# An AdaLN mixing layer with a routed one-bit FFN: both channel scales from two-part float32r sums of 32 rows, the out scale of a batch made in one place

## The chip, the cores and the metric

The kernel runs on one core of one Trainium2 chip. The metric is the device time of one execution in microseconds (us), the median over runs. A core has TensorE (PE; its weight loads are shown apart as PEld), VectorE (DVE), ScalarE (ACT), GpSimd (POOL) and SyncE (SP, which here only issues DMAs). Each works through its own list of instructions in order, and the lists meet at semaphores only.

## What is computed

The input `x` has 32 batches of 128 rows by 2048 columns. The reference, cut to what matters:

```python
h   = gelu(cond @ W0 + b0);  h = gelu(h @ W1 + b1)
att = softmax(h @ W2 + b2)                        # 32 x 8
y   = einsum('boi,bih->boh', einsum('bk,koi->boi', att, weight), x) + (att @ bias_k)[:, :, None]
routing   = softmax(y @ gate_w.T)                 # per row of y, 8 experts
in_scale  = routing @ in_channel_scale            # per row, 2048 columns
out_scale = routing @ out_channel_scale           # per row, 2048 columns
out = x + (y * in_scale) @ sign(ffn_weight).T * out_scale + ffn_bias
```

The large product is 128 x 2048 by 2048 x 2048 for each batch. The two scales are sums over only 8 experts.

## The kernel before

The signs of the weight stay in SBUF for all batches. A batch's scaled input `z = y * in_scale` is split into a high and a low float32r half (`halves`), and both are multiplied with the signs. `steps` runs one `step` per batch `b`. On TensorE a step is a list of 128 matmuls, `m` = 0 to 127 (`main`, L504): four blocks `n` of 512 output columns, in each 16 chunks `k` of the contraction, each with its high and its low half. Into that list the preparation of the next batch `q = b + 1` is woven at fixed places: the bias product after `m` = 0, the 16 chunks of `y` from `m` = 4 on (`y_chunk`, L415, two records each), the gate products at 44 (`gate_chunks`, L427, 16 products in four groups of 32 array columns), their fold at 48, the transpose of the routing at 66 (`route_transpose`, L439), and the in scale at 76 (`in_scale_chunk`, L448, 16 matmuls).

The scales are kept exact by cutting. Routing and scales are each cut into three bfloat16 parts, so that a sum over 8 experts becomes one over R = 72 rows (3 x 3 x 8). The weights of that sum, `stack`, are laid out at the start: POOL makes the three parts (L273 to L283), and SP copies them with nine DMAs into their rows (L229), after a wait for POOL and before it issues the rest of the weight pieces `w_loaded`. The out scale is made block by block: at each block's start TensorE writes 128 x 512 into `scale_bank` (`out_scale_block`, L456), ScalarE copies it to `out_scale` (L341) once VectorE has finished with the block before, and VectorE multiplies the block's result with it (`finish`, L602) and adds x and bias (L606).

ScalarE's list holds, in the start and in batch 0, also the signs: 32 pieces (L311), each after the DMA of its weight piece. What stands behind a piece in that list waits for it. VectorE's list has `y_sum` (L558), `routing` (L575 to L591), `mix` (the mixing matrix of the batch after next, L532 to L549), `z_product` (L569) and `low` (L564).

PSUM has eight banks: two for `main`, four for `ring` (the chunks of `y`, then the in scale), `scale_bank` and `small`.

Of the kernel before, what the change touches and what calls it, by code (L numbers as in the profile page):

```python
# [16 lines left out]
PARTS = 3  # L33
# [5 lines left out]
def adaln_ffn(nc, x, mlp, mixT, ffn_wT, ffn_bias, gate_scales, out):  # L39
# [6 lines left out]
    R = PARTS * PARTS * E  # L46
    SC = 2
    SPB = NC // SC
    HH = P // E
    MM = 2 * NC  # L50
    assert T == P and HH == NC and H == NB * NW and NG == NB and B % 2 == 0
# [7 lines left out]
    SCALE_AT = 76  # L59

    with ExitStack() as ctx:
# [17 lines left out]
        out_scale = sb("out_scale", [P, NW])  # L79
        bias_rows = sb("bias_rows", [P, NB * NW])  # L80
        stack = sb("stack", [R, HH, 2, P], BF16)
# [18 lines left out]
        rest = sb("rest", [P, 2, E])  # L100
        parts = sb("parts", [P, PARTS, PARTS, E], BF16)
        routeT = [sb(f"routeT{i}", [R, T], BF16) for i in range(2)]
        ones = sb("ones", [P, P])
        unit32 = sb("unit32", [32, 32])
        unit = sb("unit", [P, P], BF16)
        h1 = sb("h1", [P, B])
# [9 lines left out]
        gate_scales_in = sb("gate_scales_in", [P, 3 * P])  # L116
        cut_in = gate_scales_in[:, P:3 * P].rearrange("p (s f) -> p s f", s=2)

        att_wide = results[0][0:B, 0:B * E].rearrange("b (c e) -> b c e", e=E)
        cut_rest = results[1][:, 0:2 * P].rearrange("p (s f) -> p s f", s=2)  # L120
        cuts = out_scale[:, 0:PARTS * P].bitcast(BF16).rearrange("p (j s f) -> p j s f", j=PARTS, s=2)

# [3 lines left out]
        scale_bank = bank("scale_bank")  # L126
# [4 lines left out]
        routeT_ps = small[0:R, 3 * T + T // 2:4 * T].bitcast(BF16)  # L131
# [4 lines left out]
        gates_in = sem("gates_in")  # L136
        bias_in = sem("bias_in")
# [4 lines left out]
        cut_steps = sem("cut_steps")  # L142
        stacked = sem("stacked")
        gate_ready = sem("gate_ready")
# [35 lines left out]
        CONSTANTS = 6 + 2 + GC  # L180
# [27 lines left out]
        def _(sp):  # L208
# [3 lines left out]
            sp.dma_start(gate_scales_in[:, :], gate_scales).then_inc(gates_in, DMA)  # L212
            sp.dma_start(mix_w[:, :, :], mixT).then_inc(mixes_in, DMA)
            for u in range(NB * NG):
# [7 lines left out]
                if u == W_AHEAD - 1:  # L222


                    sp.wait_ge(cut_steps, 5)
                    for j in range(PARTS):
                        for i in range(PARTS):
                            row = (PARTS * j + i) * E
                            sp.dma_start(stack[row:row + E, :, :, :].rearrange("e h s f -> e h (s f)"),  # L229
                                         cuts[:, j, :, :].rearrange("p s f -> p (s f)")).then_inc(stacked, DMA)  # L230
# [23 lines left out]
        def _(pool):  # L254
# [10 lines left out]
            for quarter in range(GC):  # L265
# [5 lines left out]
            pool.wait_ge(gates_in, DMA)  # L271
            nc.gpsimd.tensor_copy(gate[:, 0:NC * E], gate_scales_in[:, 0:P]).then_inc(gate_ready, 1)
            nc.gpsimd.tensor_copy(cuts[:, 0, :, :], cut_in[:, :, :]).then_inc(cut_steps, 1)  # L273
            pool.wait_ge(cut_steps, 1)
            nc.gpsimd.tensor_tensor(cut_rest[:, :, :], cut_in[:, :, :], cuts[:, 0, :, :],
                                    ALU.subtract).then_inc(cut_steps, 1)
            pool.wait_ge(cut_steps, 2)
            nc.gpsimd.tensor_copy(cuts[:, 1, :, :], cut_rest[:, :, :]).then_inc(cut_steps, 1)
            pool.wait_ge(cut_steps, 3)
            nc.gpsimd.tensor_tensor(cut_rest[:, :, :], cut_rest[:, :, :], cuts[:, 1, :, :],  # L280
                                    ALU.subtract).then_inc(cut_steps, 1)
            pool.wait_ge(cut_steps, 4)
            nc.gpsimd.tensor_copy(cuts[:, 2, :, :], cut_rest[:, :, :]).then_inc(cut_steps, 1)  # L283
# [18 lines left out]
        def _(act):  # L302
# [24 lines left out]
            def route_exps(q):  # L327
                act.wait_ge(route_steps, 7 * q + 1)
                nc.scalar.activation(exps[:, :], route_logits, ACT.Exp, bias=top[:, :],
                                     accum_out=total[:, :]).then_inc(route_exp, 1)  # L330
# [5 lines left out]
            def keep_out_scale(b, n, first=False):  # L336
                act.wait_ge(out_scale_mm, NB * b + n + 1)
                if not first:

                    act.wait_ge(scaled, NB * b + n)  # L340
                nc.scalar.activation(out_scale[:, :], scale_bank[:, :], ACT.Copy).then_inc(out_scale_ready, 1)  # L341
# [18 lines left out]
            sign_pieces(6)  # L360
            keep_gate_parts(0)
            route_exps(0)
            sign_pieces(SPB)
            keep_route(0, 0)
            for g in range(NG):
                high(g, 0, 0)

            def step(b, pair, odd, more, early):
                q, nxt = b + 1, 1 - odd
                loading = early and odd == 0  # L370
                keep_out_scale(b, 0, first=loading)
                if more:
                    keep_bias(q)
                if loading:
                    sign_pieces(2 * SPB)
                keep_out_scale(b, 1)
                if more:
                    keep_gate_parts(q)
                if loading:
                    sign_pieces(2 * SPB + 2)  # L380
                if more:
                    route_exps(q)
                if loading:
                    sign_pieces(2 * SPB + 3)
                if more:
                    keep_route(q, nxt)
                if loading:
                    sign_pieces(3 * SPB)
                keep_out_scale(b, 2)
                if more:  # L390
                    for g in range(NG):
                        if loading:
                            sign_pieces(3 * SPB + 2 * (g + 1))
                        high(g, q, nxt)
                keep_out_scale(b, 3)

            steps(act, step)

# [303 lines left out]
```

## Time and profile before

| | |
|---|---|
| median of 3 runs | 1208.43 us (1207.75 to 1209.99) |
| span of the profiled execution | 1206.4 us |
| median less the span | 2.0 us |
| PE busy | 1183.8 us, 98% of the span |
| DVE busy | 608.9 us, 50% |
| ACT busy | 221.2 us, 18% |
| POOL busy | 180.0 us, 15% |

The span runs from the first to the last instruction in the profile. A busy PE is not a PE at its peak, since matmuls overlap; so the rows below also have the chain of waits, which gives every stretch of time to one instruction: a piece of 7.28 us with x32 means 32 matmuls that follow each other every 0.2275 us.

### The profile page before, as it was taken

What the parts mean: (1) busy time and instruction counts of PE and PEld (TensorE: products, weight loads), DVE (VectorE), ACT (ScalarE), POOL (GpSimd) and SP (SyncE); (2) the same over time, 40 slices, a digit from 0 to 9 for tenths busy, and PEclk for the clock granted to TensorE, in tenths of its full rate; (3) what the DMA queues carried; (4) which work ended last, traced back from release to release, by engine and by line L of the source; (5) the groups of instructions that cost most, each with busy time, mean ns of one, the idle gap of its engine ahead of it and who ended that gap; (6) DMA issues with size and microseconds to landing.
All of it is one profiled execution on the core that took longest, in us unless ns stands there. A gap on an engine that the chain in (4) does not pass through costs nothing.

```text
span 1206.4 us, 19339 instructions
## 1 busy us (share of the span) xinstructions
PE 1183.8 (98%) x7002; PEld 962.3 (80%) x7002; DVE 608.9 (50%) x1479; ACT 221.2 (18%) x456; POOL 180.0 (15%) x150
## 2 busy tenths in 40 slices
PE   4999999999999999999999999999999999999998
PEld 4778888888888888888888888888888888888876
DVE  4545555455554455554455554555544555544541
ACT  4641111111110111111111111111101111111110
POOL 1310111100111101111101111001111011111010
PEclk8899999999999999999999999999999999999999
DMA  9931211111112111111112111121121111111100
GB/s 291 387 117 59 70 51 54 52 52 70 52 52 70 52 52 70 52 52 63 52 59 69 50 55 52 52 70 52 52 70 52 52 70 52 52 62 52 61 36 35
DMA packets 47126, 86.68 MB, mean 72 GB/s; under 512 B 4488, under 2 KB 5896, under 8 KB 46984
## 3 DMA queue, kind: packets, MB, share of 16 engines
q1 hardware_dynamic: 47112, 86.49, 20.6%
q8 instruction: 10, 0.16, 0.1%
q14 instruction: 4, 0.03, 0.0%
HBM read 52.32 MB, written 33.55 MB: 71 GB/s over the span
## 4 chain that ended last, share of the span: by engine, by line
PE 96%; ACT 2%; DMA 1%; issue 1%; SPq 0%; DVE 0%; DVEq 0%; ACTq 0%
PE main L504 78%; PE ring L415 9%; PE small L427 3%; PE scale_bank L456 2%; PE ring L448 2%; ACT signs L311 1%; DMA w_loaded<-in_ffn_wT 1%; PE small L404 1%; PE small L434 0%; SPq L221 0%; ACT halves L317 0%; PE small L439 0%; DVE results L602 0%; SPq L218 0%; ACT out_scale L341 0%
## 5 line engine op out<-in xcount | busy, mean ns | idle before, releaser
L504 PE MATMUL main<-signs,halves 128*128 128x512 f32 x4096 | 1116.6, 412 | 0.8 <-DVE halves L564 0.6
L504 PEld LDWEIGHTS main<-signs,halves 128*128 128x128 f32 x4096 | 727.3, 190 | 121.3 <-issue 7.3
L289 POOL TENSOR_TENSOR xs<-xs,bias_rows 128x512 f32<-128x512 f32 x128 | 175.2, 1399 | 971.0 <-PE ring L415 937.0
L558 DVE TENSOR_TENSOR y<-ring,bias_y 128x512 f32<-128x512 f32 x128 | 88.6, 692 | 274.1 <-PE ring L415 274.1
L415 PEld LDWEIGHTS ring<-mixed,xs 128*128 128x128 f32 x1024 | 191.3, 189 | 42.2
L602 DVE TENSOR_TENSOR results<-main,out_scale 128x512 f32<-128x512 f32 x128 | 88.0, 687 | 211.7 <-PE main L504 211.7
L415 PE MATMUL ring<-mixed,xs 128*128 128x128 f32 x1024 | 194.4, 274 | 0.0
L341 ACT ACTIVATE out_scale<-scale_bank 128x512 f32<-128x512 f32 x128 | 76.0, 594 | 601.5 <-DVE results L602 601.5
L606 DVE TENSOR_TENSOR results<-results,xs 128x512 f32<-128x512 f32 x128 | 121.3, 948 | 13.3
L317 ACT ACTIVATE halves<-y 128x512 fp32r<-128x512 f32 x128 | 79.8, 632 | 156.1 <-DVE y L569 156.1
L564 DVE TENSOR_TENSOR halves<-y,halves 128x512 fp32r<-128x512 f32 x128 | 88.3, 690 | 12.9 <-ACT halves L317 6.8
L549 DVE SCALAR_TENSOR_TENSOR mixed<-mix_w,att_q,mixed 128x64 f32<-128x64 f32 x448 | 90.5, 280 | 0.0
L569 DVE TENSOR_TENSOR y<-y,ring 128x512 f32<-128x512 f32 x128 | 84.5, 682 | 4.2 <-PE ring L448 4.2
L456 PE MATMUL scale_bank<-stack,routeT 72*128 72x512 bf16 x128 | 50.3, 393 | 1.3 <-ACT out_scale L341 1.3
L448 PEld LDWEIGHTS ring<-routeT,stack 72*128 72x128 bf16 x512 | 29.4, 99 | 13.3 <-issue 13.3
L448 PE MATMUL ring<-routeT,stack 72*128 72x128 bf16 x512 | 35.0, 223 | 4.5 <-issue 4.5
L456 PEld LDWEIGHTS scale_bank<-stack,routeT 72*128 72x128 bf16 x128 | 12.5, 97 | 31.4 <-issue 29.6
L427 PEld LDWEIGHTS small<-y,gate 128*32 128x32 f32 x1024 | 25.9, 109 | 11.8 <-issue 11.4
L427 PE MATMUL small<-y,gate 128*32 128x128 f32 x1024 | 34.8, 276 | 0.0
L311 ACT ACTIVATE signs<-w_loaded 128x1024 fp32r<-128x1024 f32 x32 | 31.7, 1049 | 13.1 <-DMA w_loaded<-in_ffn_wT 13.1
L334 ACT ACTIVATE routeT<-small 72x128 bf16<-72x128 bf16 x32 | 8.7, 272 | 121.0 <-PE small L439 121.0
L575 DVE TENSOR_REDUCE top<-small 128x1 f32<-128x8 f32 x32 | 5.3, 167 | 47.6 <-PE small L434 47.6
(64 smaller groups left out, 180.6 us busy)
## 6 DMA issues: line engine op xcount, KB each, us to landing
xs<-in_x SPq DMA_DIRECT2D x128, 256.0 KB, 3.1
out<-results SPq DMA_DIRECT2D x128, 256.0 KB, 2.5
w_loaded<-in_ffn_wT SPq DMA_DIRECT2D x16, 1024.0 KB, 9.4
bias_rows<-in_ffn_bias SPq DMA_DIRECT2D x1, 1024.0 KB, 13.8
stack<-out_scale SPq DMA_DIRECT2D x9, 64.0 KB
mix_w<-in_mixT SPq DMA_DIRECT2D x1, 512.0 KB, 5.9
mlp_in<-in_mlp SPq DMA_DIRECT2D x1, 217.0 KB, 2.6
gate_scales_in<-in_gate_scales SPq DMA_DIRECT2D x1, 192.0 KB, 2.6
```

What stands on the lines that cost most here:

```text
L289: nc.gpsimd.tensor_tensor(xs[odd][:, columns(n)], xs[odd][:, columns(n)], bias_rows[:, columns(n)], ALU.add).then_inc(x_biased, 1)
L415: done = nc.tensor.matmul(ring[g][:, chunk(c % GC)], xs[odd][:, chunk(c)], mixed[:, :], start=True, stop=True)
L427: done = nc.tensor.matmul(gate_sum[quarter, :], gate[:, E * c:E * c + P // GC], y[:, c, :], start=(c < GC), stop=(c >= NC - GC))
L448: done = nc.tensor.matmul(ring[g][:, chunk(c % GC)], stack[:, c, 0, :], routeT[odd][:, :], start=True, stop=True)
L456: nc.tensor.matmul(by_chunk(scale_bank), routeT[odd][:, :], stack[:, group(n), 1, :], start=True, stop=True).then_inc(out_scale_mm, 1)
L504: done = nc.tensor.matmul(main[n % 2][:, :], halves[odd][:, k, half, :], signs[:, n, k, :], start=(m % MM == 0), stop=(m % MM == MM - 1))
L549: done = nc.vector.scalar_tensor_tensor(mixed[:, half], mix_w[:, k, half], att_q[:, k:k + 1], mixed[:, half], ALU.mult, ALU.add)
L558: nc.vector.tensor_tensor(y[:, group(g), :], by_chunk(ring[g]), bias_y[:, :].unsqueeze(1).to_broadcast([P, GC, T]), ALU.add).then_inc(y_re ...
L564: nc.vector.tensor_tensor(halves[odd][:, group(g), 1, :], y[:, group(g), :], halves[odd][:, group(g), 0, :].bitcast(F32), ALU.subtract).th ...
L569: nc.vector.tensor_tensor(y[:, group(g), :], y[:, group(g), :], by_chunk(ring[g]), ALU.mult).then_inc(z_ready, 1)
L602: nc.vector.tensor_tensor(results[n % 2][:, :], main[n % 2][:, :], out_scale[:, :], ALU.mult).then_inc(scaled, 1)
L606: nc.vector.tensor_tensor(results[n % 2][:, :], results[n % 2][:, :], xs[odd][:, columns(n)], ALU.add).then_inc(result_ready, 1)
```

## The change

It has four parts.

1. The scales are cut into two float32r parts in place of three bfloat16 ones (`PARTS` = 2), so a sum has R = 32 rows. The host lays the scales out for 128 rows: four sets of the same 32 rows, one for each block of 512 columns. A 512 KB DMA brings them (into `out_scale`'s memory, which is free at the start); POOL makes the rounded copy (`scales_high`), and one VectorE instruction makes `stack`, whose low rows are the scale less its rounded copy. The nine DMAs and POOL's cutting are gone; the gate weights come by a DMA of their own.
2. The routing has two parts, copied for four sets (`parts`, 128 columns). A float32r matmul with a unit matrix turns them. The in scale is 16 matmuls of 32 rows, in four row groups of the array: group g writes to bank `ring[g]`, and the groups take turns.
3. The out scale of a whole batch is made at one place, after `m` = 112 of the batch before (after 12 in batch 0, for batch 0 itself): four matmuls of 32 rows by 512 columns, one in each row group, into the four ring banks. ScalarE copies them one after another to an `out_scale` of four blocks. `scale_bank` is gone. The next batch's `y_chunk` waits for those copies.
4. In the start ScalarE has two sign pieces less ahead of the gate copy and of the routing copy. TensorE runs eight matmuls whose results nobody reads between the fold and the transpose of batch 0. In batch 0 the preparation of batch 1 stands 12 matmuls later.

```diff
-PARTS = 3
+PARTS = 2
+    SETS = P // R
+    OUT_AT = 112
+    FIRST_OUT_AT = 12
+    FIRST_LATER = 12
...
-            sp.dma_start(gate_scales_in[:, :], gate_scales).then_inc(gates_in, DMA)
+            sp.dma_start(gate[:, 0:NC * E], gate_w).then_inc(gates_in, DMA)
+            sp.dma_start(scales_in[:, :, :], scales).then_inc(scales_in_done, DMA)
...
-                    sp.wait_ge(cut_steps, 5)
...
-                            sp.dma_start(stack[row:row + E, :, :, :].rearrange("e h s f -> e h (s f)"),
...
+            pool.wait_ge(scales_in_done, DMA)
+            nc.gpsimd.tensor_copy(scales_high[:, :, :].bitcast(F32R), scales_in[:, :, :]).then_inc(stack_steps, 1)
...
+            def keep_out_scale(q, n, first=False):
+                act.wait_ge(out_scale_mm, q + 1)
...
+                    act.wait_ge(scaled, NB * (q - 1) + n + 1)
+                nc.scalar.activation(out_scale[:, columns(n)], ring[n][:, :], ACT.Copy).then_inc(out_scale_ready, 1)
...
-                    pe.wait_ge(z_ready, NG * q - NG + g + 1)
+                    pe.wait_ge(out_scale_ready, NB * q - NB + g + 1)
...
-                nc.tensor.transpose(routeT_ps, parts[:, :, :, :].rearrange("p j i e -> p (j i e)"),
-                                    unit[:, :]).then_inc(route_mm, 1)
+                nc.tensor.matmul(routeT_ps, parts[:, :, :, :, :].rearrange("p s j i e -> p (s j i e)"),
+                                 unit_r[:, :], start=True, stop=True).then_inc(route_mm, 1)
...
+            def in_scale(q, odd):
+
+                pe.wait_ge(route_ready, q + 1)
+                pe.wait_ge(y_ready, NG * q + NG)
+                for c in range(GC):
+                    for g in range(NG):
+                        done = nc.tensor.matmul(ring[g][:, chunk(c)], stack[rows(g), 0, chunk(c)],
+                                                routeT[odd][rows(g), :], start=True, stop=True)
+                        if c == GC - 1:
+                            done.then_inc(scale_mm, 1)
+
+            def out_scales(q, odd):
+
+                pe.wait_ge(z_ready, NG * q + NG)
+                for n in range(NB):
+                    done = nc.tensor.matmul(ring[n][:, :], routeT[odd][rows(n), :], stack[rows(n), 1, :],
+                                            start=True, stop=True)
+                done.then_inc(out_scale_mm, 1)
...
+            for _ in range(3):
+                nc.tensor.matmul(main[0][:, :], stack[:, 0, 0:P], stack[:, 1, :], start=True, stop=True)
+            for _ in range(3):
+                nc.tensor.matmul(by_chunk(main[0]), unit[:, :], unit[:, :].unsqueeze(1).to_broadcast([P, GC, P]),
+                                 start=True, stop=True)
+            for _ in range(2):
+                nc.tensor.matmul(main[0][:, 0:2 * P], stack[:, 0, 0:P], stack[:, 1, 0:2 * P], start=True, stop=True)
...
+                    if at == OUT_AT:
+                        out_scales(q, nxt)
...
+            dve.wait_ge(stack_steps, 1)
+            nc.vector.scalar_tensor_tensor(stack[:, :, :], scales_high[:, :, :], is_low[:, :], scales_in[:, :, :],
+                                           ALU.mult, ALU.add).then_inc(stacked, 1)
```

The places that move, as each engine's list has them. First TensorE in a batch that is not the first, from the fold of the gate products to the block after next, in the kernel before (`small<-unit,parts` is the transpose, `ring<-routeT,stack` the in scale, `scale_bank` the out scale of a block):

```order
L434 MATMUL small<-fold,gate_parts 128x8
L504 MATMUL main<-signs,halves 128x512 x15
L456 MATMUL scale_bank<-stack,routeT 128x512
L504 MATMUL main<-signs,halves 128x512 x3
L439 MATMUL small<-unit,parts 72x128
L504 MATMUL main<-signs,halves 128x512 x10
L448 MATMUL ring<-routeT,stack 128x128 x16
L504 MATMUL main<-signs,halves 128x512 x19
L456 MATMUL scale_bank<-stack,routeT 128x512
L504 MATMUL main<-signs,halves 128x512 x32
```

The same stretch in the changed kernel:

```order
L411 MATMUL small<-fold,gate_parts 128x8
L492 MATMUL main<-signs,halves 128x512 x18
L416 MATMUL small<-unit_r,parts 128x128
L492 MATMUL main<-signs,halves 128x512 x10
L428 MATMUL ring<-routeT,stack 128x128 x16
L492 MATMUL main<-signs,halves 128x512 x36
L437 MATMUL ring<-stack,routeT 128x512 x4
```

The single matmuls at the blocks' starts are gone, and four stand together 36 matmuls behind the in scale.

Next ScalarE at the start, from the first signs to the halves of batch 0, before:

```order
L311 ACTIVATE signs<-w_loaded 128x1024 x2
L321 ACTIVATE bias_y<-small 128x128
L311 ACTIVATE signs<-w_loaded 128x1024 x4
L325 ACTIVATE gate_parts<-small 128x128
L329 ACTIVATE exps,total<-small,top 128x8
L311 ACTIVATE signs<-w_loaded 128x1024 x2
L334 ACTIVATE routeT<-small 72x128
L317 ACTIVATE halves<-y 128x4x128 x4
L341 ACTIVATE out_scale<-scale_bank 128x512
```

And in the changed kernel:

```order
L287 ACTIVATE signs<-w_loaded 128x1024 x2
L297 ACTIVATE bias_y<-small 128x128
L287 ACTIVATE signs<-w_loaded 128x1024 x2
L301 ACTIVATE gate_parts<-small 128x128
L305 ACTIVATE exps,total<-small,top 128x8
L287 ACTIVATE signs<-w_loaded 128x1024 x2
L310 ACTIVATE routeT<-small 128x128
L293 ACTIVATE halves<-y 128x4x128 x4
L287 ACTIVATE signs<-w_loaded 128x1024 x4
L320 ACTIVATE out_scale<-ring 128x512 x4
```

The gate copy now stands behind four sign pieces in place of six, the routing copy behind six in place of eight. The routing copy no longer needs the fourth weight piece.

Last SP at the start, before:

```order
L211 DMA mlp_in<-in_mlp 128x434
L212 DMA gate_scales_in<-in_gate_scales 128x384
L213 DMA mix_w<-in_mixT 128x1024
L218 DMA w_loaded<-in_ffn_wT 128x4x512
L221 DMA xs<-in_x 128x512 x4
L218 DMA w_loaded<-in_ffn_wT 128x4x512 x2
L229 DMA stack<-out_scale 8x16x256 x9
L218 DMA w_loaded<-in_ffn_wT 128x4x512 x2
```

And in the changed kernel:

```order
L199 DMA mlp_in<-in_mlp 128x434
L200 DMA gate<-in_gate_w 128x128
L201 DMA out_scale<-in_scales 128x1024
L202 DMA mix_w<-in_mixT 128x1024
L207 DMA w_loaded<-in_ffn_wT 128x4x512
L210 DMA xs<-in_x 128x512 x4
L207 DMA w_loaded<-in_ffn_wT 128x4x512 x4
```

The nine DMAs between the third and the fourth weight piece are gone, and 384 KB more stand ahead of the first.

## Rows read from the trace of the kernel before

**Rows 1.** The page: busy time of PE, and the chain that ended last, by engine.

```profile
PE 1183.8 (98%) x7002; PEld 962.3 (80%) x7002; DVE 608.9 (50%) x1479; ACT 221.2 (18%) x456; POOL 180.0 (15%) x150
...
PE 96%; ACT 2%; DMA 1%; issue 1%; SPq 0%; DVE 0%; DVEq 0%; ACTq 0%
```

**Rows 2.** Chain of waits over one batch: start us, length us, what.

```profile
560.26 0.24 PE main L504
560.50 0.22 PE ring L415 x2
...
563.72 1.01 PE small L427 x32
564.73 1.12 PE main L504 x4
...
570.43 0.06 PE small L439
...
572.86 0.91 PE ring L448 x16
573.77 4.38 PE main L504 x19
578.15 0.23 PE scale_bank L456
578.39 7.28 PE main L504 x32
...
596.89 0.24 PE main L504
```

**Rows 3.** Instructions by tile in that batch, durations ns min/median/max, first to last start us.

```profile
L427 PE MATMUL small<-y,gate x32: 272/273/297, 563.6 to 564.5; 128*32 128x128 f32 x32
L504 PEld LDWEIGHTS main<-signs,halves x128: 186/188/202, 560.4 to 596.5; 128*128 128x128 f32 x128
L448 PEld LDWEIGHTS ring<-routeT,stack x16: 97/98/101, 572.7 to 573.5; 72*128 72x128 bf16 x16
```

**Rows 4.** Timeline of the same batch: start us, us, engine, line, operation.

```profile
577.58 0.68 DVE L569 TENSOR_TENSOR y<-y,ring 128x512 f32<-128x512 f32 x1
...
586.49 0.60 ACT L341 ACTIVATE out_scale<-scale_bank 128x512 f32<-128x512 f32 x1 [5.55 <-DVE results L602]
```

**Rows 5.** Timeline of the start, in order of time.

```profile
7.34 11.35 SPq L229 DMA_DIRECT2D stack<-out_scale  x9
...
17.84 1.28 PE L427 MATMUL small<-y,gate 128*32 128x128 f32 x32
...
19.39 2.00 ACT L311 ACTIVATE signs<-w_loaded 128x1024 fp32r<-128x1024 f32 x2 [1.30 <-DMA w_loaded<-in_ffn_wT]
...
24.13 0.32 PE L439 MATMUL small<-unit,parts 128*72 128x128 bf16 x1 [2.14 <-DVE parts L585]
...
26.70 2.00 ACT L311 ACTIVATE signs<-w_loaded 128x1024 fp32r<-128x1024 f32 x2 [4.12 <-DMA w_loaded<-in_ffn_wT]
...
28.61 0.25 ACT L334 ACTIVATE routeT<-small 72x128 bf16<-72x128 bf16 x1
...
31.81 0.77 PE L504 MATMUL main<-signs,halves 128*128 128x512 f32 x1 [0.55 <-DVE halves L564]
```

**Rows 6.** Stretches of the start: busy us by engine, granted clock, DMA share, GB/s.

```profile
19.20:22.70 3.50, 0.39 (x2) 0.30 (x2) 0.25 (x2) 2.52 (x5) 0.00 (x0) 1.00 0.94 197
22.70:36.30 13.60, 7.10 (x32) 5.72 (x33) 9.65 (x33) 6.82 (x11) 0.00 (x0) 0.50 1.06 376
...
15.00:25.00 10.00, 4.83 (x62) 3.90 (x60) 5.07 (x18) 4.53 (x7) 0.00 (x0) 0.88 0.97 248
25.00:35.00 10.00, 5.48 (x27) 4.48 (x28) 7.59 (x21) 5.52 (x10) 0.00 (x0) 0.50 1.05 386
```

**Rows 7.** Timeline where batch 0 ends and batch 1 begins.

```profile
68.05 2.00 ACT L311 ACTIVATE signs<-w_loaded 128x1024 fp32r<-128x1024 f32 x2
...
72.64 0.39 PE L456 MATMUL scale_bank<-stack,routeT 72*128 72x512 bf16 x1 [1.35 <-ACT out_scale L341]
```

More of the change, by code:

```diff
@@ L36, with adaln_ffn @@
 W_AHEAD = 3
-def adaln_ffn(nc, x, mlp, mixT, ffn_wT, ffn_bias, gate_scales, out):
+def adaln_ffn(nc, x, mlp, mixT, ffn_wT, ffn_bias, gate_w, scales, out):
     B, T, H = x.shape
@@ L269, in _ @@
                   .then_inc(constants, 1)
[L271 to L283, printed above, removed]
+            nc.gpsimd.memset(low_rows[:, :], 0.0).then_inc(constants, 1)
+            nc.gpsimd.tensor_copy(unit_r[:, :], unit[:, :]).then_inc(constants, 1)
+            pool.wait_ge(constants, CONSTANTS - 1)
+            nc.gpsimd.affine_select(out=low_rows[:, :], in_=low_rows[:, :], compare_op=ALU.not_equal, fill=1.0,
+                                    base=-E, pattern=[[-2 * E, P // (2 * E)], [-1, E]], channel_multiplier=1)\
+              .then_inc(constants, 1)
+            pool.wait_ge(scales_in_done, DMA)
+            nc.gpsimd.tensor_copy(scales_high[:, :, :].bitcast(F32R), scales_in[:, :, :]).then_inc(stack_steps, 1)
             def add_bias(q, odd):
@@ L491, in step @@
                 loading = early and odd == 0
+                later = FIRST_LATER if loading else 0
                 for m in range(NB * MM):
                     n, k, half = m // MM, m % MM // 2, m % 2
-                    if m % MM == 0:
-                        out_scale_block(b, odd, n, first=loading and n == 0)
-                        if not (loading and n < 2):
-                            pe.wait_ge(scaled, NB * b + n - 1)
+                    if m % MM == 0 and not (loading and n < 2):
+                        pe.wait_ge(scaled, NB * b + n - 1)
                     if loading and half == 0 and k % SC == 0:
@@ L682 @@
            a["L0_cond_b1"][:, None], np.broadcast_to(a["L0_cond_b2"], (B, E)), a["L0_cond_bias_k"]]
[L683 to L684 removed]
+    scales = np.stack([a["L0_ffn_in_channel_scale"].reshape(E, -1, 512), a["L0_ffn_out_channel_scale"].reshape(E, -1, 512)])
+    sets = scales.shape[2]
+    scales = np.broadcast_to(scales.transpose(2, 1, 0, 3)[:, None], (sets, P_ // sets // E, E, 2, 512))
     laid = {
@@ L690 @@
         "ffn_bias": a["L0_ffn_bias"],
-        "gate_scales": np.concatenate(gate_scales, 1),
+        "gate_w": a["L0_ffn_gate_w"].reshape(E, H // P_, P_).transpose(2, 1, 0).reshape(P_, -1),
+        "scales": scales.reshape(P_, 2, 512),
     }
```

163 lines of the change are left out of this document (72 added, 91 removed).

## The prediction

> **What bounds the kernel now.** I read the busy times first: PE is busy for 98% of the span and holds 96% of the chain that ended last [rows 1]. So the time is TensorE's list, and an edit counts by what it does to that list; other engines count only where PE waits for them. Next I read the chain over one batch: a batch takes 596.89 - 560.26 = 36.63 us, and each of its pieces is PE [rows 2]. There is no wait in a regular batch to be won back, only work. The third view is the start: PE reaches its first product with the signs at 31.81 us [rows 5], and there it does wait. So the change is costed twice: per batch, on PE's list, and once in the start.
>
> The profiled execution spans 1206.4 us, and the median of the runs is 2.0 us more. That rest lies outside the first and last instruction and I leave it as it is: savings on the span are taken off 1208.4.
>
> **What is removed, per batch.** A main matmul takes 7.28 / 32 = 0.2275 us [rows 2].
> - Out scale: 0.23 us for each block, so 4 x 0.23 = 0.93 a batch with what is rounded off [rows 2].
> - In scale: 0.91 us for 16 bfloat16 matmuls, and the 19 main matmuls behind it take 4.38 in place of 19 x 0.2275 = 4.32, so 0.97 [rows 2].
> - Transpose: 0.06 us [rows 2].
>
> That is 1.96 us a batch.
>
> **What is added, per batch.** No row of before has row groups or float32r at 128 columns; both are bounded. The nearest row is the gate product: it too works in four groups of the array, by columns. Its 32 records take 1.01 us, and the 4 main matmuls behind it 1.12 in place of 0.91, so a visit costs 1.22 us [rows 2]. A float32 record of 128 columns takes 0.22 / 2 = 0.11 us when it has the whole array (a y chunk is two) [rows 2]; 32 of them one after another would be 3.5. In 8 rounds of four they are 8 x 0.11 = 0.88. So groups do run side by side, and what is left, 1.22 - 0.88 = 0.34 us, is the price of going into groups and out of them.
>
> The Trainium skill (TensorEngine Tiling (Array Packing), Key Properties) says that changing the tiling mode drains the engine, which speaks against this change, for it adds two visits a batch. The trace agrees as far as those 0.34 us go; were the rule false for rows, the sum below would be 63 x 0.34 = 21 us better.
>
> - Out scale, after: four float32r matmuls of 512 columns. Side by side they are one main matmul long: 0.34 + 0.23 = 0.57. One after another: 0.34 + 4 x 0.23 = 1.26. I take 0.57, by the gate rows, since the four use different rows, banks and weights. Saving 0.93 - 0.57 = 0.36, 32 times: 11.5 us.
> - In scale, after: 16 in 4 rounds. A round is 0.057 (the bfloat16 pace, 0.91 / 16), 0.11 (a float32 record) or 0.22 (a whole float32 product of 128 columns). A float32r load lasts 188 ns against 98 for bfloat16 [rows 3], as a float32 one does, so the bfloat16 pace is unlikely; one record per float32r product speaks against 0.22. I take 0.11: 0.34 + 0.44 = 0.78. Ends: 0.57 and, one after another, 0.34 + 16 x 0.11 = 2.10. Saving 0.97 - 0.78 = 0.19, 31 times (the first is in the start): 5.9 us.
> - Transpose, after: 128 float32r columns in place of 72 bfloat16 ones; between 0.06 and 0.22, taken as 0.11. Loss 0.05, 31 times: 1.6 us.
>
> Regular batches: 11.5 + 5.9 - 1.6 = 15.8 us.
>
> What hides the rest. ScalarE still makes four copies of 0.60 us a batch [rows 4]. They now follow the out scale at `m` = 112, about 16 main matmuls ahead of the next batch. That place waits for the last `z_product`, which ends at 577.58 + 0.68 = 578.26 [rows 4]; `m` = 112 comes 16 x 0.2275 = 3.6 us ahead of 585.67, at 582.0, so 3.7 us are spare. The fourth copy needs the last block's `finish`, as at 586.49 now [rows 4], and behind it on ScalarE stands the next bias copy, as before. The y chunk that needs this bank stands 28 matmuls into the batch, over 6 us later. The shorter routing on VectorE is worth nothing: PE does not wait for it.
>
> **The start.** Now: the gate products end at 17.84 + 1.28 = 19.12 us, but ScalarE copies them only after two more signs (19.39 + 2.00 = 21.39); PE then waits 2.14 us for the routing, and the transpose is at 24.13; its copy stands behind the fourth weight piece's signs (26.70, after 4.12 us without work) and comes at 28.61 [rows 5]. That piece is late because SP sits in the nine stack DMAs from 7.34 for 11.35 us [rows 5], and the DMAs move 248 GB/s from 15 to 25 us in place of 386 [rows 6].
>
> After: 384 KB more stand ahead of the weights, 1.0 us at 386 GB/s. The gate copy waits for the gate products alone: 19.2, 2.1 us earlier, and the transpose moves to 22.0. The routing copy stands behind the third piece's signs: that piece landed at 19.4 [rows 5], now about 20.4, its two signs last to 22.4, and the exponentials ahead of them give about the same. So the copy is at 22.6 in place of 28.61: 6.0 us. VectorE's new instruction for `stack` and POOL's copy lie before 10 us, behind PE's warm-up, if the scales land by about 8 us.
>
> PE's clock: the granted clock is 0.50 (1.2 of 2.4 GHz) from 22.7 to 36.3 us, so the main matmuls from 31.81 on run at half speed for 4.5 us, which costs 2.3 [rows 5, 6]. The eight new matmuls fill most of the 2.14 us wait; they can save between none and all of this. Batch 0 also ends with ScalarE: its last signs end at 68.05 + 2.00 = 70.05, and PE waits 1.35 us for an out scale copy before batch 1 at 72.64 [rows 7]. The copy wait goes. The signs are late next: the weights come 4 us earlier at best (138 GB/s over 10 us is 1.4 MB or 3.6 us, stack's 576 KB are 1.5, less the 1.0), which lets batch 1 begin no earlier than some 5.5 us before 72.64 if DMA and ScalarE keep their distance, and 9 if ScalarE catches up. I take 7 us, with 5 and 9 as ends.
>
> **Sum.** 15.8 + 7 = 22.8; 1208.4 - 22.8 = 1185.6 us.
>
> **The rivals.**
> - *A narrow float32r product costs a whole float32 one.* The in scale is 0.34 + 4 x 0.22 = 1.22 and the transpose 0.22. Batches: 11.5 - 31 x 0.25 - 31 x 0.16 = -1.2; with the start 1208.4 + 1.2 - 7 = 1203. For it: the y chunk's 0.22. Against: float32r at 512 columns runs four times faster than that per column.
> - *The row groups run one after another, and it is slower.* In scale 2.10, out scale 1.26: batches lose 31 x 1.13 + 32 x 0.33 + 1.6 = 47 us, less 7: 1249. If only the weight loads queue (0.11 each), the out scale is 0.34 + 0.23 + 3 x 0.11 = 0.90: 1237. It decides from where transpose, in scale and out scale together exceed 1.96 + 7 / 31 = 2.2 us a batch; I forecast 1.46. For it: a float32r load of 128 columns is as long as a float32 one, and 16 of them stand in each in scale. Against: the gate product's groups, loads included. The Trainium skill (TensorE: Matmul & The Clock Gate, LDWEIGHTS) lets a load's time go by its columns alone, so that 32 rows cost what 128 cost; with the loads in a queue that is this rival. Its section on packing measured 3.07 times for four row groups of 32 rows, which as an estimate would make the out scale 0.34 + 0.30.
> - *Everything cheap.* In scale rounds at 0.057, a free transpose, 9 us in the start: 1185.6 - 31 x 0.21 - 1.6 - 2 = 1175.5.
> - *The moved copies take back the start.* In batch 0 four sign pieces stand ahead of the out scale copies, and the y chunks of batch 1 wait for those. If that eats 4 us: 1190.
>
> **How the numbers follow.** Forecast (1177 to 1193, with the copies rival in it) 0.56; narrow float32r (1194 to 1208) 0.22; everything cheap (below 1177) 0.08; groups in a row 0.14. Below 1174 and above 1208 I leave out about 0.18. A measurement of this kernel can tell about 0.2%, 2.4 us, from no change. Faster is the first three less the upper end of the second: 0.80; same 0.06; slower 0.14.
>
> **What would show it.** In the chain of a batch: 128 main matmuls as before, an in scale of some 0.5 us and an out scale of some 0.3 with their surroundings 0.34 longer, and a period near 36.1. Starts of the four row groups' matmuls close together, or 0.1 us or more apart, tell the groups' rival. A float32r transpose of 0.2 us would tell the narrow one. The start is right if the routing copy comes at 22 to 23 us and batch 1 begins at 64 to 67. The forecast falls if the four out scale matmuls take over 0.6 us, or if PE waits at a batch's start.

## The result: 1188.3 us, and the profile after

| | before | after |
|---|---|---|
| median | 1208.1 us (1207.6 to 1210.0) | 1188.3 us (1188.2 to 1188.7) |
| span of the profiled execution | 1206.4 us | 1186.6 us |

The ratio is 0.983 [0.9815, 0.9844]: 19.8 us less, where 22.8 were forecast. The page of the changed kernel answers [rows 1]: first the busy time of each engine, then the chain that ended last, then the costliest groups (busy us, mean ns of one, idle before).

```profile
PE 1169.7 (99%) x7010; PEld 952.2 (80%) x7010; DVE 600.3 (51%) x1417; ACT 217.9 (18%) x456; POOL 178.9 (15%) x148
...
PE 97%; ACT 1%; DVE 1%; DMA 0%; issue 0%; DVEq 0%; ACTq 0%
...
L428 PE MATMUL ring<-routeT,stack 32*128 32x128 f32 x512 | 21.3, 283 | 0.6 <-ACT routeT L310 0.6
L437 PE MATMUL ring<-stack,routeT 32*128 32x512 f32 x128 | 16.3, 495 | 0.0
```

TensorE's list still sets the time. The two new lines show 0.6 us and 0.0 of idle time before them in the whole run, and the 0.6 is batch 0's (0.61 at 23.41 below), so no later batch has a wait for either scale.

The chain of waits over one batch, after (start us, length us, what), answers [rows 2]:

```profile
561.73 0.60 PE ring L428 x16
562.33 8.39 PE main L492 x36
570.72 0.44 PE ring L437 x2
571.16 3.85 PE main L492 x16
575.01 0.22 PE small L381 x2
...
589.00 1.01 PE small L404 x32
590.01 1.12 PE main L492 x4
...
597.87 0.60 PE ring L428 x16
```

From in scale to in scale it is 597.87 - 561.73 = 36.14 us, against 36.63 before: 0.49 a batch, 0.51 forecast. Both scales are visits to row groups. The in scale is 0.60, and the 36 main matmuls behind it take 8.39 where 36 x 0.2275 = 8.19: 0.80 with its surroundings (0.78 forecast). The out scale is 0.44, and the 16 behind it take 3.85 in place of 3.64: 0.65 in the chain, 0.57 forecast.

The same places, instruction by instruction (duration ns min/median/max, first to last start us):

```profile
L428 PE MATMUL ring<-routeT,stack x16: 267/270/325, 561.7 to 562.1; 32*128 32x128 f32 x16
...
L437 PE MATMUL ring<-stack,routeT x4: 489/497/500, 570.6 to 570.7; 32*128 32x512 f32 x4
...
L416 PE MATMUL small<-unit_r,parts x1: 221/221/221, 559.2 to 559.2; 128*128 128x128 f32 x1
```

Start by start in the trace, the four out scale matmuls begin within 10 ns, though each has 512 columns. The in scale's begin in rounds of four, 1 to 6 ns apart, and the next round begins 0.10 to 0.15 us after the last start of the one before.

The start, after, in order of time (start us, us, engine, line, operation, [idle before]); it answers [rows 5]:

```profile
18.63 1.28 PE L404 MATMUL small<-y,gate 128*32 128x128 f32 x32
...
19.98 0.28 ACT L301 ACTIVATE gate_parts<-small 128x128 f32<-128x128 f32 x1 [1.29 <-PE small L404]
...
23.04 2.83 DVE L541 SCALAR_TENSOR_TENSOR mixed<-mix_w,att_q,mixed 128x64 f32<-128x64 f32 x14
23.09 0.26 ACT L310 ACTIVATE routeT<-small 128x128 fp32r<-128x128 f32 x1
...
23.41 0.67 PE L428 MATMUL ring<-routeT,stack 32*128 32x128 f32 x16 [0.61 <-ACT routeT L310]
...
25.78 1.28 DVE L561 TENSOR_TENSOR y<-y,ring 128x512 f32<-128x512 f32 x2
...
27.99 4.96 PE L492 MATMUL main<-signs,halves 128*128 128x512 f32 x13 [3.92 <-DVE halves L556]
```

The routing copy comes at 23.09 in place of 28.61, close to what was forecast. The first main matmul comes at 27.99 in place of 31.81, only 3.8 us earlier. Between them TensorE is idle for 3.92 us, and VectorE's own list accounts for 1.7 of it: the in scale ends at 24.08, but ahead of the first product with `y` (L561, 25.78) stand the last 14 instructions of `mix` for batch 1, from 23.04 to 25.87.

Two stretches answer [rows 6] (the granted clock, the DMA share and GB/s stand last):

```profile
15.00:25.00 10.00, 7.99 (x93) 6.28 (x91) 6.43 (x25) 4.98 (x9) 0.00 (x0) 1.00 1.05 387
...
24.90:31.70 6.80, 3.71 (x9) 2.96 (x10) 5.94 (x13) 3.88 (x6) 0.00 (x0) 0.50 1.06 390
```

Part of the start is this execution's own. The 48 matmuls of the warm-up (`main<-unit`) took 5.25 us here and 4.18 before: here they start 0.11 us apart to the last one, before the last 20 start 0.055 apart, and the trace's first record of the granted clock, at full, is at 14.67 us here and at 12.45 before. So the gate products start at 18.63 in place of 17.84.

The bias product of batch 1 starts at 68.90 us after, at 73.11 before: the start gives 4.2 us. From there to the end of the span it is 1117.70 us against 1133.29: the batches give 15.6.

### The profile page after: what moved, and what is told of

Its sections match the earlier page's. It is cut to its first block, busy times and chain, and to the rows that moved or that the text cites. A ratio compares the mean times of both kernels' runs of the same rounds, so it can differ in the third digit from the quotient of the medians.

```text
span 1186.6 us, 19160 instructions
## 1 busy us (share of the span) xinstructions
PE 1169.7 (99%) x7010; PEld 952.2 (80%) x7010; DVE 600.3 (51%) x1417; ACT 217.9 (18%) x456; POOL 178.9 (15%) x148
## 4 chain that ended last, share of the span: by engine, by line
PE 97%; ACT 1%; DVE 1%; DMA 0%; issue 0%; DVEq 0%; ACTq 0%
PE main L492 81%; PE ring L392 10%; PE small L404 3%; PE ring L428 2%; PE ring L437 1%; ACT signs L287 1%; PE small L381 1%; PE main L458 0%; PE small L411 0%; DVE mixed L541 0%; DMA mlp_in<-in_mlp 0%; ACT halves L293 0%; PE small L416 0%; ACT L333 0%; PE ring L451 0%
## 5 line engine op out<-in xcount | busy, mean ns | idle before, releaser
L492 PE MATMUL main<-signs,halves 128*128 128x512 f32 x4096 | 1095.7, 406 | 4.5 <-DVE halves L556 3.9
L492 PEld LDWEIGHTS main<-signs,halves 128*128 128x128 f32 x4096 | 720.0, 189 | 136.2 <-issue 17.9
L320 ACT ACTIVATE out_scale<-ring 128x512 f32<-128x512 f32 x128 | 69.5, 599 | 181.8 <-PE ring L437 96.7
L561 DVE TENSOR_TENSOR y<-y,ring 128x512 f32<-128x512 f32 x128 | 84.5, 681 | 2.7 <-PE ring L428 2.7
L301 ACT ACTIVATE gate_parts<-small 128x128 f32<-128x128 f32 x32 | 8.9, 278 | 418.2 <-PE small L404 418.2
L310 ACT ACTIVATE routeT<-small 128x128 fp32r<-128x128 f32 x32 | 8.9, 277 | 111.4 <-PE small L416 111.4
L428 PEld LDWEIGHTS ring<-routeT,stack 32*128 32x128 f32 x512 | 16.8, 185 | 11.6 <-issue 10.8
L428 PE MATMUL ring<-routeT,stack 32*128 32x128 f32 x512 | 21.3, 283 | 0.6 <-ACT routeT L310 0.6
L437 PE MATMUL ring<-stack,routeT 32*128 32x512 f32 x128 | 16.3, 495 | 0.0
```

The costliest lines, as they stand in the source:

```text
L320: nc.scalar.activation(out_scale[:, columns(n)], ring[n][:, :], ACT.Copy).then_inc(out_scale_ready, 1)
L492: done = nc.tensor.matmul(main[n % 2][:, :], halves[odd][:, k, half, :], signs[:, n, k, :], start=(m % MM == 0), stop=(m % MM == MM - 1))
L561: nc.vector.tensor_tensor(y[:, group(g), :], y[:, group(g), :], by_chunk(ring[g]), ALU.mult).then_inc(z_ready, 1)
```

## The experiments

Each is the changed kernel with one edit, except three near the end, which put edits together. "Batch 1" is the start of the first bias product (L381) of batch 1, so that what lies behind it is the regular part. Times of several runs are medians of four. The kernel before, run beside them, had medians from 1208.1 to 1208.7 us, so a difference of less than about 0.7 us is not shown by the times.

**Side by side, or one after another.** Three kernels ask what makes the row groups cheap. The first changes the order only:

```diff
-                for c in range(GC):
-                    for g in range(NG):
+                for g in range(NG):
+                    for c in range(GC):
```

> The in scale's 16 matmuls in another order: all four of one row group, then the next group, so that neighbours share their rows of the array. The theory (four groups work at once, and a round of four costs what one costs, 0.10 to 0.11 us, set by the weight load of a group) has the in scale at about 0.34 + 16 x 0.11 = 2.1 us in place of 0.80, a batch of 37.4 us in place of 36.14, and a time of 1188.3 + 31 x 1.3 = 1229 us. The rival (the short in scale comes from the smaller sums alone, whatever the groups) has a batch of 36.1 and 1188 us.

It took 1189.2 us, one run, with a period of 36.16. Its chain:

```profile
562.21 0.63 PE ring L428 x16
562.84 8.39 PE main L492 x36
```

So writing one group's four matmuls behind one another costs next to nothing: 0.03 us. My theory of an order that has to take turns fell. By itself that also fits the rival, that the sums are cheap for being small. The next kernel settles it, for there the sixteen are of the same size and all in one row group:

```diff
-                        done = nc.tensor.matmul(ring[g][:, chunk(c)], stack[rows(g), 0, chunk(c)],
-                                                routeT[odd][rows(g), :], start=True, stop=True)
+                        done = nc.tensor.matmul(ring[g][:, chunk(c)], stack[rows(0), 0, chunk(c)],
+                                                routeT[odd][rows(0), :], start=True, stop=True)
```

> All 16 in scale matmuls read the 32 rows of the first row group, so that every block of columns is scaled as the first one: what is computed differs from the reference there, and the work is of the same size. The order by groups changed nothing, though the four matmuls of a group stood next to each other, so one theory is that each row group takes its own matmuls from the list as it comes free, whatever their order; it has 16 in one group one after another, 0.34 + 16 x 0.11 = 2.1 us for 0.80, a batch of 37.4 and a time of 1229 us. The rival (float32r matmuls of 32 rows run four at a time wherever they stand) has a batch of 36.1 and 1188 us.

1228.9 us, one run. The chain over the in scale:

```profile
579.03 1.93 PE ring L428 x16
580.97 8.39 PE main L492 x36
```

1.93 in place of 0.60, one matmul every 0.12 us; 31 x 1.33 = 41 us, and the time is 40.6 us longer. So it is the row groups, not the size of the sums. The same was asked of the out scale:

```diff
-                    done = nc.tensor.matmul(ring[n][:, :], routeT[odd][rows(n), :], stack[rows(n), 1, :],
+                    done = nc.tensor.matmul(ring[n][:, :], routeT[odd][rows(0), :], stack[rows(0), 1, :],
```

> All four out scale matmuls read the same 32 rows, those of the first row group, so that all blocks are multiplied with the first block's out scale: what is computed differs from the reference there, and the work is of the same size. The theory (the four run side by side only because they stand in four row groups) has them one after another, 3 x 0.23 = 0.69 us more: a batch of 36.8 and 1188.3 + 32 x 0.69 = 1210 us. The rival (four in a row cost one because of the one wait and the smaller sum) has 36.14 and 1188 us.

1209.2 us, one run; the chain over the out scale:

```profile
579.78 1.13 PE ring L437 x4
580.91 3.85 PE main L492 x16
```

Four matmuls of 512 columns take 1.13 in one group and 0.44 in four. The gain of the out scale hangs on this: with 0.69 us a batch more the kernel is back where it was before the change.

**The price of a visit.** The four out scale matmuls are done as two and two, with two main matmuls between:

```diff
...
                     if at == OUT_AT:
-                        out_scales(q, nxt)
+                        out_scales(q, nxt, range(2))
+                    if at == OUT_AT + 2:
+                        out_scales(q, nxt, range(2, 4))
```

> The out scale's four matmuls are made two and two, with two main matmuls between the pairs. The theory (going into row groups and out of them costs 0.34 us, and a pair takes as long as four) has each batch longer by 0.34 + 0.23 = 0.57 us: a batch of 36.7 and 1188.3 + 31 x 0.57 = 1206 us. The rival (no price for the visit, two matmuls take half of what four take) has 36.14 and 1188 us; a rival between them, a price of 0.34 with pairs that cost half, 36.5 and 1199 us.

1207.9 us, one run, and a period of 36.77 and 36.80 by turns. The chain:

```profile
579.22 0.43 PE ring L437
579.64 0.66 PE main L493 x2
580.30 0.43 PE ring L437 x2
580.73 3.44 PE main L493 x14
```

Two matmuls cost as much as four did (0.43), and the two main matmuls between take 0.66 in place of 0.46. The second visit costs 0.43 + 0.20 = 0.63 us; 31 or 32 of them are 20 us. One visit is thus about 0.4 us beyond the matmul's own 0.23 (0.34 was my term, from the gate product), and to bring all four blocks to one place is what pays for the change: four visits at that price, 4 x 0.63 = 2.5 us as an estimate, would have cost more than the four bfloat16 matmuls did (0.93).

**The start.** What the start fell short of (4.2 us in place of 7) had two candidates, so I moved each alone. The first puts batch 1's mixing matrix behind the halves on VectorE:

```diff
-            mix(1)
             z_halves(0, 0)
+            mix(1)
```

> One thing: in the start VectorE makes the mixing matrix of batch 1 (22.33 to 25.87 us in the changed kernel) behind the halves of batch 0 and not ahead of them. The theory (this mixing matrix is what PE waits for since the routing copy comes early, 1.7 us from the end of the in scale at 24.08 to the first product with it at 25.78) has the first main matmul at 26.3 in place of 27.99 us; the time falls by 1 to 2 us, to about 1186.8. The rival (the wait is ScalarE's halves or the clock, and the last signs set the end of batch 0 anyway) has 1188.3 us.

1187.5 us, 0.9827 [0.9811, 0.9843] of before; first main matmul at 25.50 (27.99 after), batch 1 at 67.42 (68.90). Its start:

```profile
17.81 1.28 PE L404 MATMUL small<-y,gate 128*32 128x128 f32 x32
...
25.50 4.80 PE L492 MATMUL main<-signs,halves 128*128 128x512 f32 x13 [2.25 <-DVE halves L556]
```

Its waits from 28 to 70 us (engine, line, waited for: us, times, longest), of ScalarE, TensorE and the loads:

```profile
ACT gate_parts L301 <- PE small L404: 5.8, 1, 5.8
...
PE small L381 <- DVE mixed L541: 1.3, 1, 1.3
...
PEld main L492 <- ACT signs L287: 2.4, 6, 0.7
```

The first main matmul is 2.5 us earlier, but 0.8 of these are the warm-up, for the gate products start at 17.81 here and at 18.63 in the changed kernel's profile. From the start of the gate products to the first main matmul it is 7.69 us here and 9.36 there, so the move is worth 1.7 us, as expected. (It is 9.36 in the six other kernels too that leave this stretch alone, and 7.69 in all four that make the matrix, or part of it, behind the halves, wherever the gate products start.) At batch 1 it is 1.5 us earlier, and the time is 0.8 us shorter, which is hardly clear of the noise; how much of the 1.7 us reaches the end is not shown better than that. ScalarE sits idle for 5.8 us ahead of batch 1's gate copy, and then TensorE's loads wait six times for signs that ScalarE could have made in that time. So the second puts more sign pieces ahead of that step's gate copy (three more), exponentials (two more) and routing copy (two more):

```diff
-                    sign_pieces(2 * SPB)
+                    sign_pieces(2 * SPB + 3)
...
-                    sign_pieces(2 * SPB + 2)
+                    sign_pieces(2 * SPB + 4)
...
-                    sign_pieces(2 * SPB + 5)
+                    sign_pieces(2 * SPB + 7)
```

> One thing: in batch 0 ScalarE makes three more sign pieces ahead of the copy of the gate sums, for which it waits 6.98 us with nothing to do. The theory (batch 0 is also held up by ScalarE's signs, which it makes without a pause from 55 to 65 us while PE waits for them) has the sign waits of 2.4 us gone and the start 1.5 to 2 us shorter, 1186.5 us. The rival (the weight pieces land too late for that, and ScalarE waits for them instead) has 1188.3 us.

1187.3 us, 0.9822 [0.9806, 0.9839]. First main matmul at 28.16, as after; batch 1 at 67.77, 1.1 us earlier, with the same late warm-up (gate products at 18.80); the time is 1.1 us shorter. Both together:

> Both moves, the mixing matrix of batch 1 behind the halves of batch 0 and three sign pieces ahead of the gate copy. If the two waits stand one behind the other, the gains add up: 3 to 4 us, 1185 us. If the signs alone set the end of batch 0, the time is that of the signs moved alone; if DMA sets it, 1188 us.

1186.3 us, 0.9816 [0.98, 0.9833]; batch 1 at 66.27, and what TensorE waits for from 24 to 70 us is

```profile
PE main L492 <- DVE halves L556: 2.2, 1, 2.2
PE small L381 <- DVE mixed L541: 1.3, 1, 1.3
```

The two gains add (1.5 + 1.1 = 2.6 us at batch 1; 0.8 + 1.1 and 2.0 in the times), but to less than the 3 to 4 us expected, and TensorE's waits for signs are not in the list any more.

Two parts of the change's own start were undone, one at a time. Without the eight matmuls whose results nobody reads:

```diff
-            for _ in range(3):
-                nc.tensor.matmul(main[0][:, :], stack[:, 0, 0:P], stack[:, 1, :], start=True, stop=True)
...
```

> One thing: the eight matmuls between fold and transpose, whose results nobody reads, are taken out. The theory (they do not keep the clock, which fell to half at 24.9 us in the changed kernel all the same and rose at 31.7) has 1188.3 us, with the stretch at half clock beginning at most one such stretch earlier. The rival (they save the half clock from beginning at 21 to 22 us and put off the rise) has 1 to 2 us more, 1190 us.

1188.6 us, 0.9835 [0.9819, 0.9852], batch 1 at 68.81: 0.3 us more, no difference that shows. Its half clock is longer, 10.2 us (22.7 to 32.9) in place of 6.8, though its gate products start 0.8 us earlier (17.86):

```profile
22.70:32.90 10.20, 6.71 (x29) 4.97 (x29) 7.37 (x21) 5.85 (x8) 0.00 (x0) 0.50 1.06 394
```

So in these two executions the half clock is shorter with the eight matmuls, but the time does not show it. With ScalarE's two sign pieces back where they stood:

```diff
-            sign_pieces(4)
+            sign_pieces(6)
             keep_gate_parts(0)
...
-            sign_pieces(6)
+            sign_pieces(SPB)
             keep_route(0, 0)
```

> One thing undone: ScalarE's first sign pieces stand as before the change, six ahead of the gate copy and eight ahead of the routing copy. The theory of the prediction (without the move the routing copy waits for the fourth weight piece, which lands earlier now but not before 22 us) has the gate copy 1 us later and the routing copy at about 25 in place of 23.09 us; but since VectorE's mixing matrix holds the next step until 25.78 us anyway, only 0.5 to 1 us of that shows: 1189 us. The rival (the whole delay shows) has 1190.5 us, and if the signs decide the end of batch 0, the earlier signs give it back: 1188.3 us.

1189.7 us, 0.9848 [0.9827, 0.9868]:

```profile
22.23 1.99 ACT L287 ACTIVATE signs<-w_loaded 128x1024 fp32r<-128x1024 f32 x2
...
24.12 0.27 ACT L310 ACTIVATE routeT<-small 128x128 fp32r<-128x128 f32 x1
```

The gate copy is at 21.04, the routing copy at 24.12, the first main matmul at 29.03 and batch 1 at 69.91: 1.0 us later than in the changed kernel at the last three. Since the gate products start at 17.80 here, it is 11.23 us from there to the first main matmul, against 9.36: by that the move is worth 1.9 us, and 1.4 by the times. Even so, with ScalarE's list as it was before, the routing copy comes 4.5 us earlier than the 28.61 of before [rows 5]; with the move and the same start of the gate products it came at 22.26 (the kernel with the matrix moved), 6.4 us earlier. So most of that gain is not the move but the fourth weight piece, which stands ahead of it: ScalarE makes its signs at 22.23 without a wait, where before it waited 4.12 us and made them at 26.70 [rows 5]. The piece comes sooner without the nine DMAs: from 15 to 25 us the DMAs move 387 GB/s in the changed kernel and 248 before [rows 6].

Last, the half clock. The kernel with both moves got eight more 512-column matmuls (sixteen in all) between the in scale of batch 0 and its first main matmul:

```diff
+            for _ in range(8):
+                nc.tensor.matmul(by_chunk(main[0]), unit[:, :], unit[:, :].unsqueeze(1).to_broadcast([P, GC, P]),
+                                 start=True, stop=True)
```

> Both moves in the start (mixing matrix behind the halves, three sign pieces ahead of the gate copy), and eight more matmuls of 512 columns that nobody reads, behind the in scale of batch 0, where PE waits 2.3 us for the first product. The theory (the clock falls to half for 3.4 us there, from 26.3 to 29.7 us with the two moves alone, because PE has little to do after the in scale) has no stretch at half clock behind 26 us, and 1.7 us less: 1184.5 us. The rival (the clock falls from what lies before, or the signs and DMAs set the end of batch 0) has 1186.3 us.

1187.3 us, 0.9825 [0.9802, 0.9847]: no gain on 1186.3. The granted clock (ahead of DMA share and GB/s) from the first main matmul on:

```profile
25.48:33.24 7.76, 4.88 (x23) 3.61 (x24) 6.36 (x23) 6.71 (x10) 0.00 (x0) 1.00 1.06 396
33.24:36.65 3.41, 3.41 (x12) 2.93 (x11) 0.00 (x0) 3.41 (x6) 0.30 (x1) 0.50 1.01 390
```

The first thirteen matmuls now ran at the full 2.4 GHz, but the half clock came at 33.24 us, 7.8 us behind the first main matmul, where it came at 26.28 with the two moves alone; it lasts 3.41 us in both. In the other three runs of this kernel the mean granted clock was 0.998, 1.000 and 0.996, for 1187.35, 1186.08 and 1189.23 us: so the half clock's length differs from run to run, and the run without it took about as long as the two moves alone. Ahead of the half clock of the profiled run stands a wait of TensorE's (timeline):

```profile
28.64 0.51 PE L437 MATMUL ring<-stack,routeT 32*128 32x512 f32 x4
32.02 0.49 PE L381 MATMUL small<-mixed_b,ones 128*128 128x128 f32 x2 [2.88 <-DVE mixed L544]
```

The mixing matrix that I had moved behind the halves is now what is late. VectorE had 1.68 us without work ahead of the products, so the matrix was split (shown against the kernel with the sixteen, and without the new arguments of `mix`):

```diff
...
+            mix(1, 0, 3)
             z_halves(0, 0)
-            mix(1)
+            mix(1, 3)
```

> e10_more_fillers again, with batch 1's mixing matrix split: its first 8 of 18 instructions stand ahead of the products with z (where VectorE waited 1.7 us for TensorE), the other 10 behind the halves. Theory: in e10 the half clock came back at 33.2 us because TensorE stood idle for 2.9 us ahead of batch 1's bias product, waiting for the mixing matrix and not for ScalarE's copies. Then the first main matmul stays at 25.5 to 25.7, the wait falls to 1.0 to 1.5 us, and batch 1 begins at about 66; below that the weights hold it, whose DMAs run at full rate until about 61 us. Time 1185 to 1186. Rival: ScalarE's copies or signs hold batch 0 anyway, the wait only moves there, and the time stays at 1187.3.

1184.7 us (1184.6 to 1185.2), 0.9801 [0.9784, 0.9817]: 3.6 us better than the changed kernel, and the best of all. Timeline, and the granted clock:

```profile
25.49 3.23 PE L495 MATMUL main<-signs,halves 128*128 128x512 f32 x13 [0.41 <-DVE halves L560]
28.65 0.51 PE L437 MATMUL ring<-stack,routeT 32*128 32x512 f32 x4
30.55 0.49 PE L381 MATMUL small<-mixed_b,ones 128*128 128x128 f32 x2 [1.39 <-DVE mixed L545]
```

```profile
25.50:29.00 3.50, 3.50 (x17) 2.51 (x17) 3.40 (x8) 2.46 (x4) 0.00 (x0) 1.00 1.05 385
29.00:33.00 4.00, 2.35 (x15) 1.62 (x12) 1.49 (x8) 4.00 (x7) 0.00 (x0) 1.00 1.07 408
33.00:37.00 4.00, 4.00 (x25) 3.54 (x24) 0.69 (x1) 4.00 (x7) 0.64 (x1) 1.00 1.01 387
```

The wait is 1.39 us in place of 2.88, the clock is full in all these stretches (0.999 to 1.000 in the mean of each of the four runs), and batch 1 is at 65.10 (67.69 without the split, 66.27 with the two moves alone, 68.90 in the changed kernel). The split without the eight matmuls was not run, so what it is worth by itself is not shown. In the changed kernel and the seven whose start alone differs, the stretch from batch 1 to the end of the span takes 1117.7 us within 0.03, so what a start gained at batch 1 is what the span gained. The theory held. The rival fell, though a wait of 0.26 us for ScalarE's copies does show, at 32.22.

## Why the prediction was right, and where it was off

**What bounds it: right.** TensorE's list, in every kernel here.

**Out scale, 11.5 us: right, by its mechanism.** I took the four as side by side, one matmul long, with 0.34 around them: 0.57, measured 0.65. So 0.93 - 0.65 = 0.28 was won, 0.36 forecast. The one-group kernel shows that "side by side" carries the term: without it 0.69 us a batch are lost, more than the whole gain.

**In scale, 5.9 us: right.** 0.78 was worked out, 0.80 measured (0.97 - 0.80 = 0.17 won, 0.19 forecast). The rounds of 0.11 that I chose between 0.057 and 0.22 are there: starts 0.10 to 0.15 us apart, round by round.

**The visit, 0.34 us: right in kind, a little small.** The Trainium skill (TensorEngine Tiling (Array Packing), Key Properties) says that a change of the tiling mode drains the engine; the trace agrees as far as that a visit has a price, with 0.63 us for a second one of which 0.23 is the matmul itself. That draining is what costs the 0.4 no run here can tell.

**Transpose, 1.6 us lost: mis-sized.** I took 0.11 for "128 float32r columns in place of 72 bfloat16 ones". That misread the row: 72 were the columns of the weights, and 128 columns stream in both kernels (128*72 128x128 in [rows 5], 128*128 128x128 after). Its piece of the chain in the changed kernel, between main matmuls:

```profile
591.25 4.21 PE main L492 x18
595.47 0.06 PE small L416
595.52 2.35 PE main L492 x10
```

It is 0.06, as in [rows 2]: no loss. The misses, 0.08 + 0.02 a batch short at the two scales and 0.05 won back here, nearly cancel with 0.04 that nobody forecast: the main matmuls behind the old transpose and behind a block's single matmul took 2.37 us (ten, at 570.49 in the trace of before) and 0.70 (three, at 569.73), where ten take 2.35 now and three 0.68. The regular part was 15.8 forecast and 15.6 measured, and that it is so close is in part luck.

**The start, 7 us: the step that failed.** Measured 4.2, under the low end of 5, and batch 1 at 68.90, outside the 64 to 67 that was to show it right. Its first half held: the routing copy was forecast at 22.6 and came at 23.09, behind a warm-up that ended about 0.8 us late. That is not the change's doing: with the same code up to there the 48 matmuls took 4.18 to 5.30 us in the eleven experiments, and the gate products started at 17.79 to 18.87. What of it is left at batch 1 is not known. Then the steps that I left out:

- *I did not ask what is late next behind the routing copy.* I took it that the main matmuls follow it as before (31.81 - 28.61 = 3.2 us). Before, VectorE had made batch 1's mixing matrix while it waited for the late routing copy. With that cover gone it stood in the way: 1.7 us at the first main matmul, counted from the gate products, and 0.8 in the time, as the kernel without it shows.
- *ScalarE at batch 0's end was named, but not its wait.* I set that end by the last signs, and these did hold it. What I had not seen is that they are late because ScalarE stands idle at the gate copy of batch 1, for 6.98 us in the changed kernel (1.38 before); moving them is worth 1.1 us.
- *The half clock.* I gave the eight matmuls between none and all of 2.3 us. The kernel without them says none that shows in the time (0.3 us). They fill a wait, but a longer one, 3.92 us, follows, and half speed comes in it (granted 0.50 from 24.9 to 31.7 us). In the kernel whose longest wait was 1.39 us it did not come.

The kernel with all three mended starts batch 1 at 65.10, 8.0 us before the 73.11 of before, and takes 1184.7 us: the 7 us are there, but the change as made takes 4.2 of them.

**The rivals.** Narrow float32r fell with the transpose (0.06, not 0.22) and the rounds of 0.11. Groups in a row fell with the starts 1 to 6 ns apart, and the one-group kernels show what it would have cost: 1.93 and 1.13 us, or 2.13 and 1.34 with the main matmuls behind them, where 2.10 and 1.26 were worked out with the visit in them. "Everything cheap" was right in the transpose alone. The moved copies taking back the start did not show: after the copies TensorE's first wait of the changed kernel is for signs, at the end of batch 0.

**Left open.** How the half clock is decided: the profiled runs show it behind waits of TensorE of 1.87 us (the kernel without the eight matmuls) to 3.93, and not in the one kernel whose longest was 1.39; but its length differs between runs of one kernel, and one run of the kernel with the sixteen had none. They show no more than that.

## What to carry to other kernels

A sum over few rows is cheap in row groups when four of them run at once and all of them share one visit: count visits first (0.4 us each here), then matmuls. When a step comes earlier, read every list that it was late for, not the critical engine's alone: what used that wait as cover (here a 3.5 us block on VectorE) is the next thing in the way. An order that hides a block behind one wait should be asked again after every change to that wait: moving the block as a whole won 0.8 us and made it late for the next step, and splitting it, with that next wait on the path, won 2.6 (1187.3 to 1184.7). And before two profiles of a start are compared, look where each one's first common step lies: here the warm-up alone moved it by up to 1.1 us.

## What the runs showed of the hardware

- Matmuls of different row groups need not take turns in the list. With one group's four behind one another the sixteen took 0.63 us, against 0.60 in turns and 1.93 in one group. Their starts came in rounds of four, 10 to 16 ns apart, the first four within 40 ns; those of one group start 0.11 to 0.16 us apart in the one-group kernel. In the trace the four records that raise the semaphore, which stand 4th, 8th, 12th and 16th in the list, are the last four to start, all within 40 ns. So the groups started out of the list's order, and what the text above says of an engine's list (in order) does not hold for them. The Trainium skill (TensorE: Matmul & The Clock Gate, Part 3 on packing small matmuls) says that matmuls keep the program's order in their starts; the measurement differs, and it decides for these four row groups.
- A float32r product of 128 columns on the whole array costs 0.06 us in the chain, as the bfloat16 one before did, though its load lasts 187 ns in place of 111: a single load of that length does not show in the chain.
- In the profiled runs the half clock moved with the wait: eight matmuls more moved it from 26.3 to 33.2 us, with the same 3.41 us of length, and a new wait of 2.88 us stood ahead of it there; with that wait cut to 1.39 us it did not come. It also differs from run to run of one kernel: the mean granted clock was 0.996 to 1.000 in the four runs with the eight matmuls.
